# Graph layer on one core: two of four root columns of each chunk come from an on-chip lookup, and lookup codes from ScalarE

## The diff under test

Per chunk, the first LS = 2 of the 4 dinv[src] columns are looked up on the chip instead of gathered, AHEAD = 4 chunks before they are used; GpSimd gathers the other two. The codes are no longer one-hots from four VectorE comparisons of 512 but signs from four ScalarE passes of 768 (512 for dst, 256 for src); a table of differences of neighbouring degree rows, halved, replaces the table of degrees so that the sum over signs gives the same value. The lookup takes 48 matmuls a chunk instead of 32 and six selects instead of four; the src lookup has one PSUM bank for both chunk slots. The order of the steps in VectorE's and TensorE's chunk loop changes, and the transposed sums have one PSUM bank instead of two.

```diff
+LS = 2
+LW = (TPC + LS) * P
+AHEAD = 4
-        ps_ag = [ps[:, 3 + s, 0:EF] for s in range(2)]
+        ps_ag = ps[:, 3, 0:EF]
+        ps_look = [[... as before, for t in range(TPC)]
+                   + [ps[:, 4, t * LC:(t + 1) * LC] for t in range(LS)] for s in range(2)]
+        def looked(c):
+            return slice(0 if c.real() else EC, LW if c.back(-AHEAD).real() else EC)
 # sync: row codes of dst (chunk c) and of src (chunk c + 4), broadcast to all partitions
+            def rows_in(c):
+                s = c.back(-AHEAD)
+                if c.n + AHEAD >= 2:
+                    sp.wait_ge(q_hot, c.n + AHEAD - 1)
...
+            each_chunk(rows_in, 2, 0, -AHEAD)
 # scalar, sums_pass
+                if c.n < CH:
+                    act.wait_ge(q_row[c.slot], rows_landed(c))
+                    if c.n + AHEAD >= 2:
+                        act.wait_ge(q_look, c.n + AHEAD - 1)
...
+                    for i in range(LQ):
+                        ins = act.activation(l_hot[c.slot][:, i, looked(c)], l_row[:, c.slot, looked(c)], ACT.Sign,
+                                             bias=step_r[:, i:i + 1])
+                    ins.then_inc(q_hot, 1)
 # tensor, before sums_pass: the table of differences, once
+            for a in range(2):
+                for g in range(LQ):
+                    pe.matmul(ps_step[a][:, g // 2, g % 2, :], step_d[:, :], parts[:, g, a, :], start=True, stop=False)
+                    mm = pe.matmul(ps_step[a][:, g // 2, g % 2, :], (step_n if g else step_p)[:, :], parts[:, (g - 1) % LQ, a, :],
+                                   start=False, stop=True)
 # tensor, sums_pass (b = c - 1, d = c - 3)
+            def look(b, tiles):
+                for t in tiles:
+                    for g in range(LQ):
+                        for a in range(2):
+                            mm = pe.matmul(ps_look[b.slot][t], l_hot[b.slot][:, g, t * P:(t + 1) * P], steps[:, g, a, :],
+                                           start=g == 0 and a == 0, stop=g == LQ - 1 and a == 1)
+                return mm
                 ... transposes of w_x, as before ...
+                if b.real():
+                    if b.n + AHEAD >= 2:
+                        pe.wait_ge(q_sel, b.n + AHEAD - 1)
+                    mm = look(b, range(TPC))
...
                 if d.real():
                     pe.wait_ge(q_f, d.n + 1)
-                    if d.after(2):
-                        pe.wait_ge(q_v, 6 * (d.n - 1))
+                    if d.n >= 1:
+                        pe.wait_ge(q_v, 6 * (d.n - 1) + 5)
                     ... transposes of fsum ...
+                if b.back(-AHEAD).real():
+                    if b.n + AHEAD >= 1:
+                        pe.wait_ge(q_sel, b.n + AHEAD)
+                    look(b, range(TPC, TPC + LS)).then_inc(q_look, 1)
 # vector, index set-up: the six small passes of place() now run for src too
+            place(rtmp, rows[:, 7, :], rlook[0], 5)
+            place(rsorted, rscol, rlook[1], 11)
 # vector, sums_pass (m = c - 2, g = c - 4)
+                if c.real():
+                    dve.wait_ge(q_pow, RS * (d.n + AHEAD))
+                    dve.wait_ge(g_d[c.n % 4], 16 * (TPC - LS) * (c.n // 4 + 1))
+                    dve.tensor_copy(d_all[:, c.n * TPC:c.n * TPC + LS], rstds[other][:, 2 * TPC:ew]).then_inc(q_put, 1)
                 root_step(1)
                 ... w_x ...
                 root_step(2)
-                    for i in range(LQ):
-                        ins = dve.tensor_scalar(l_hot[:, c.slot, i, :], l_row[:, c.slot, :], iota_r[:, i:i + 1],
-                                                None, ALU.is_equal)
-                    ins.then_inc(q_hot, 1)
+                if g.real():
+                    ... the four v_e passes (before: after the scan and root_step(5)) ...
                 ... root steps 3 and 4, the scan, root steps 5 to 8, vc_e ...
+                    for t in range(TPC + LS):
+                        n, at_col = (m.n, lcol) if t < TPC else (m.n + AHEAD, scol)
...
+                        ins = dve.scalar_tensor_tensor(l_sel[t], iota_cf[:, 0:LC], at_col[:, tile:tile + 1],
+                                                       ps_look[m.slot][t], ALU.is_equal, ALU.mult,
+                                                       accum_out=evars[other][:, TPC + t:TPC + t + 1])
+                    ins.then_inc(q_sel, 1)
 # gpsimd
-                for t in range(TPC):
+                for t in range(LS, TPC):
                     column = c * TPC + t
                     pool.indirect_dma_start(d_all[:, column:column + 1], None, dinv_t, at(c, t)).then_inc(g_d[c % 4], 16)
```

More of the change, by code:

```diff
@@ L36 @@
 LC = CH * J // LQ
-LR = P * LQ
+LS = 2
+LW = (TPC + LS) * P
+AHEAD = 4
 EARLY = 2
@@ L84, in run_chunks, with each_chunk @@
         body(Chunk(unroll, n // unroll, n % unroll))
-def each_chunk(body, unroll, skew):
-    for n in range(CH + skew):
+def each_chunk(body, unroll, skew, first=0):
+    for n in range(first, CH + skew):
         body(Chunk(unroll, n // unroll, n % unroll))
@@ L108, in build @@
         look_t = nc.dram_tensor("look_t", (EP,), F16).ap()
+        look_s = nc.dram_tensor("look_s", (EP,), F16).ap()
         src_perm = nc.dram_tensor("src_perm", (EP, 1), I32).ap()
@@ L137, in build @@
         vc_e = sb("vc_e", [P, 2, TPC, D])
-        sm = sb("sm", [P, 64])
+        sm = sb("sm", [P, 80])
         idx = sb("idx", [P, ECH, 16], I32)
@@ L145, in build @@
         lcol = sb("lcol", [P, TILES])
+        scol = sb("scol", [P, TILES])
         iota_cf = sb("iota_cf", [P, CH * J], F16)
@@ L156, in build @@
         iota_r = sb("iota_r", [P, LQ])
+        step_r = sb("step_r", [P, LQ])
+        step_d = sb("step_d", [P, P], BF16)
+        step_n = sb("step_n", [P, P], BF16)
+        step_p = sb("step_p", [P, P], BF16)
         wx_d = sb("wx_d", [P, HC])
@@ L172, in build @@
         rwin = xT[0:ROWS, 0, 0:RE + 2].bitcast(I32)
-        rlook = rows[:, 6, :].bitcast(F16)[:, 0:RE]
+        rlook = [rows[:, 6, i * P:(i + 1) * P].bitcast(F16) for i in range(2)]
+        rscol = cT[0:ROWS, 768:768 + RE]
         rsrc = xT[0:ROWS, 0, 260:260 + RE].bitcast(I32)
@@ L198, in build @@
         parts = xT[:, 0, :].bitcast(BF16)[:, 0:LQ * 2 * LC].rearrange("p (g a b) -> p g a b", g=LQ, a=2)
-        l_hot = sq[:, :, :].rearrange("p a b -> p (a b)").bitcast(BF16).rearrange("p (s g e) -> p s g e", s=2, g=LQ)
-        l_row = cT[:, 0:EC].bitcast(F16).rearrange("p (s e) -> p s e", s=2)
-        l_sel = xT[:, 1, 0:TPC * LC].rearrange("p (t b) -> p t b", t=TPC)
+        steps = zT[:, 0, :].bitcast(F16)[:, 0:LQ * 2 * LC].rearrange("p (g a b) -> p g a b", g=LQ, a=2)
+        l_hot = [a[:, :, :].rearrange("p a b -> p (a b)").bitcast(F16)[:, 0:LQ * LW].rearrange("p (g e) -> p g e", g=LQ)
+                 for a in (sq, outb)]
+        l_row = cT[:, 0:LW].bitcast(F16).rearrange("p (s e) -> p s e", s=2)
+        l_sel = [a[:, 1, t * LC:(t + 1) * LC] for a, n in ((xT, TPC), (zT, LS)) for t in range(n)]
         halves = lambda a: [a[:, i * EC:(i + 1) * EC] for i in range(2)]
@@ L217, in build @@
         ps_w = [ps[0:D, s, :] for s in range(2)]
-        ps_ag = [ps[:, 3 + s, 0:EF] for s in range(2)]
+        ps_ag = ps[:, 3, 0:EF]
         look_bank = lambda s, t: (5, 6, 7, 2)[2 * s + t // 2]
-        ps_look = [[ps[:, look_bank(s, t), (t % 2) * LC:(t % 2 + 1) * LC] for t in range(TPC)] for s in range(2)]
+        ps_look = [[ps[:, look_bank(s, t), (t % 2) * LC:(t % 2 + 1) * LC] for t in range(TPC)]
+                   + [ps[:, 4, t * LC:(t + 1) * LC] for t in range(LS)] for s in range(2)]
+        ps_step = [ps[:, 4 + 2 * a:6 + 2 * a, 0:2 * LC].rearrange("p b (h c) -> p b h c", h=2) for a in range(2)]
         hist = ps[:, 0:2, 0:CH * J // 2]
@@ L307, in build @@
         q_ed = sem("q_ed")
+        q_put = sem("q_put")
+        q_step = sem("q_step")
         q_part = sem("q_part")
@@ L349, in x_chunk, with rows_landed @@
             return t[bass.ds(c * NCH, NCH), :].rearrange("(p j) d -> p (j d)", j=J), P
+        def looked(c):
+            return slice(0 if c.real() else EC, LW if c.back(-AHEAD).real() else EC)
+        def rows_landed(c):
+            return 16 * sum((0 <= n < CH) + (0 <= n + AHEAD < CH) for n in range(-AHEAD + (c.n + AHEAD) % 2, c.n + 1, 2))
         def settled(eng):
@@ L400, in _ @@
             sp.wait_ge(s_ri, 11)
-            sp.dma_start(look_t.rearrange("(q e) -> q e", e=RE), rlook).then_inc(s_same, 16)
-            sp.wait_ge(s_same, 48)
+            sp.dma_start(look_t.rearrange("(q e) -> q e", e=RE), rlook[0]).then_inc(s_same, 16)
+            sp.wait_ge(s_ri, 17)
+            sp.dma_start(look_s.rearrange("(q e) -> q e", e=RE), rlook[1]).then_inc(s_same, 16)
+            sp.wait_ge(s_same, 64)
             sp.wait_ge(s_attr, 32)
@@ L405, in _ @@
             sp.wait_ge(d_z, CH)
[L407 to L417, removed]
+            def rows_in(c):
[3 more added lines that the diff above has]
+                if c.real():
```

(152 more changed lines are left out.)

## What the kernel has to compute

```python
deg  = ones(N).at[src].add(1.0)
dinv = rsqrt(deg)
w    = dinv[src] * dinv[dst]
y    = segment_sum(w[:, None] * x[src], dst, N) + (dinv * dinv)[:, None] * x
x    = layernorm(x + y)
# the second layer: messages gelu(gelu([x[src], x[dst], attr] @ W_m1 + b_m1) @ W_m2 + b_m2),
# summed over src or dst rows, combined with x by two more layers, added to x, layernorm again
```

## Baseline

| what | value |
|---|---|
| measured, median | 1619.78 us |
| the profiled execution, its own time | 1622.44 us |
| its span | 1620.8 us |
| busy: TensorE / VectorE / ScalarE / GpSimd | 1008.6 / 1141.8 / 698.0 / 1209.5 us |
| 660 to 848 us: busy share of TensorE / VectorE / ScalarE; granted clock | 69% / 93% / 28%; 0.84 |
| 848 to 990 us: the same | 68% / 96% / 32%; 0.86 |
| 1106 to 1354 us (messages stage): TensorE busy share; granted clock | 96%; 0.97 |
| ScalarE pass out of PSUM, mean of one: 128 x 512 (L496) / 128 x 1024 (L519) | 595 / 1114 ns |
| starts of vc_e (L1099) in three neighbouring chunks of the sums pass | 743.58, 750.23, 757.47 us |
| starts of the four selects (L1105) of one chunk | 743.99, 744.33, 744.67, 745.01 us |

### Profiler output for the unedited kernel

The page is one execution under the profiler, slowest core; times in us unless marked ns, Lnnn a source line. Parts: engine busy times, 40 slices in busy tenths (PEclk is TensorE's granted clock), DMA queues, the critical chain, the costliest instruction groups (busy, mean ns, idle before and its releaser), DMA issues. The chain is left out here.

```text
span 1620.8 us, 23487 instructions
## 1 busy us (share of the span) xinstructions
PE 1008.6 (62%) x5753; PEld 600.2 (37%) x5753; DVE 1141.8 (70%) x3597; ACT 698.0 (43%) x1572; POOL 1209.5 (75%) x1188
## 2 busy tenths in 40 slices
PE   1992777777777775576666662004999999920000
PEld 0220344444444443466566662002555555510000
DVE  2998899999999996699999996002777777720000
ACT  1792666666666664033333333002666666610000
POOL 0787777777777777777777777777777777777775
PEclk9995899999999998778888896556999999965555
DMA  5102455555555652111111220012333333100000
GB/s 152 24 20 47 141 181 179 188 196 192 179 179 187 191 177 90 51 41 41 41 41 52 59 62 29 23 40 58 84 75 82 78 78 79 55 23 23 22 19 8
DMA packets 111479, 141.25 MB, mean 87 GB/s; under 512 B 60676, under 2 KB 71721, under 8 KB 111305
## 3 DMA queue, kind: packets, MB, share of 16 engines
q10 hardware_dynamic: 27527, 80.42, 14.5%
q0 software_dynamic: 37632, 29.82, 8.2%
q1 hardware_dynamic: 46230, 30.00, 7.3%
HBM read 77.90 MB, written 68.11 MB: 90 GB/s over the span
## 5 line engine op out<-in xcount | busy, mean ns | idle before, releaser
L1234 POOL DMA_INDIRECT x_all<-in_x_dram,idx x392 | 432.1, 1102 | 160.8 <-issue 119.2
L1254 POOL DMA_INDIRECT x1t<-x_all,idx x196 | 196.4, 1002 | 59.7 <-issue 59.1
L1279 POOL DMA_INDIRECT out_dram<-x_all,idx x196 | 195.7, 998 | 59.7 <-issue 58.8
L1244 POOL DMA_INDIRECT d_all<-dinv_t,idx x196 | 192.8, 984 | 59.8 <-issue 52.5
L1270 POOL DMA_INDIRECT x_all<-x1t,idx x196 | 190.2, 970 | 61.4 <-issue 53.2
L708 PE MATMUL ps<-xT,sq 128*128 128x196 bf16 x1568 | 185.5, 291 | 51.5 <-DVE xT L1105 47.0
L708 PEld LDWEIGHTS ps<-xT,sq 128*128 128x128 bf16 x1568 | 167.1, 115 | 64.4 <-issue 52.2
L666 PE MATMUL ps<-xT,wx_d 64*96 64x512 f32 x392 | 138.4, 641 | 38.4 <-ACT cT L508 38.4
L1146 DVE TENSOR_TENSOR_SCAN x_in<-x_in,ps 64x512 f32<-64x512 f32 x49 | 62.9, 1284 | 123.3 <-PE ps L753 120.7
L536 ACT ACTIVATE t_e<-vc_e 128x64 f32<-128x64 f32 x196 | 47.7, 244 | 235.4 <-DVE vc_e L1099 235.4
L508 ACT ACTIVATE cT<-ps,bc 96x512 f32<-96x512 f32 x196 | 123.0, 678 | 3.5 <-PE ps L666 3.4
(11 more groups left out here) (154 smaller groups left out, 2335.0 us busy)
## 6 DMA issues: line engine op xcount, KB each, us to landing
x_in<-in_x_dram ACTq DMA_DIRECT2D x48, 512.0 KB, 4.0
x1t<-x_in ACTq DMA_DIRECT2D x48, 512.0 KB, 4.7
out_dram<-outb ACTq DMA_DIRECT2D x48, 512.0 KB, 4.9
x_in<-next_t SPq DMA_DIRECT2D x49, 256.0 KB, 3.4
x_all<-in_x_dram,idx POOLq DMA_INDIRECT x392, 2.7
mask<-prev_t SPq DMA_DIRECT2D x49, 128.0 KB
cT<-look_t SPq DMA_DIRECT2D x49, 128.0 KB
d_all<-dinv_t,idx POOLq DMA_INDIRECT x196
```

The lines of the kernel that those rows point to most:

```text
L1234: pool.indirect_dma_start(x_e[:, c, t, h, :], None, x, at(c, h * TPC + t)).then_inc(g_x[c % 4], 16)
L1244: pool.indirect_dma_start(d_all[:, column:column + 1], None, dinv_t, at(c, t)).then_inc(g_d[c % 4], 16)
L1254: pool.indirect_dma_start(x1t, at(c, 2 * TPC + t), x_e[:, c, t, 1, :], None, bounds_check=N - 1, oob_is_err=False).then_inc(q_sc[c % 4], 16)
L1279: pool.indirect_dma_start(out, at(k, 3 * TPC + t), x_e[:, k, t, 0, :], None, bounds_check=N - 1, oob_is_err=False).then_inc(r_sc[n % 4], 16)
```

## Forecast, written ahead of the run

The sums pass replaces GpSimd as the limit: first masked rows at 709 us, 43 x 6.7 and a tail of 21 give 1018, last scatters 1023 instead of 1105. That 82 us saving, shaded to 76, gives 1544 us, range 1518 to 1580.

## On the chip

New time over old: 1.0848, so slower.

| | before | after |
|---|---|---|
| measured, median | 1619.3 us (4 runs, 1618.37 to 1621.16) | 1756.84 us (4 runs, 1756.53 to 1760.73) |
| ratio to before, 95% interval | | 1.0848 [1.0829, 1.0867] |
| span of the profiled execution | 1620.8 us | 1755.2 us |
| VectorE busy, 750 to 950 us | 192.75 us | 109.39 us |
| granted clock, 750 to 950 us | 0.86 | 0.80 |

The account below looks back on a forecast made before the run.

Parts of the forecast that it names:

- 98 indirect gathers of GpSimd at 1.29 us each: GpSimd's root gathers: 98 fewer, at 1.29 us each, free GpSimd 126 us earlier.
- what would set the end: Sums pass, hidden behind GpSimd with 100 us to spare, becomes the limit, as scatters wait for ScalarE's masked x1 rows.
- the first scatter: GpSimd: with 98 fewer gathers it is free for scatters near 723 us, before the change 848.9 us.
- I take 6.7 us: Sums pass: period of 6.7 us a chunk, little of the source lookup hidden, granted clock near 0.85 to 0.9.
- Four sign passes of ScalarE: ScalarE in the sums pass: four added 768-wide passes, about 0.85 us each, 3.4 us on top of some 2.
- the selects came at 0.34 us: VectorE in the sums pass: two more selections a chunk, at a pitch of 0.34 us.
- 32 matmuls took 2.89 us at the high clock: TensorE lookup: 32 matmuls take 2.88 us at the high clock; the 48 after the change take 4.3 us.
- the last masked rows: ScalarE, end of the sums pass: 709, then 43 x 6.7 and a tail of 21, giving 1018 us.
- the first masked rows: ScalarE, start of the sums pass: 709 us instead of 691.7, after about 15 us of chunks ahead and tables, 2 index set-up.
- the last scatter: GpSimd, end of the x1t scatters: last ones issued at 1023 us instead of 1105, 82 us less.
- The strongest way to end slower: Sums pass: low-clock TensorE matmuls, ScalarE passes and selections in sequence, 9 us a chunk, about 1634 us; slower in all 0.04.
- The 0.85 us of the forecast: ScalarE: one 768-wide pass takes about 0.85 us, by the profile page's 512- and 1024-wide passes.

## Looking back

### Why the prediction was wrong

**What was forecast.** 1544 us, 75 us faster: 98 indirect gathers of GpSimd at 1.29 us each would go, GpSimd would then wait for the sums pass, and that pass would take 6.7 us a chunk. Measured: 1756.8 us, 137.5 us slower, with a pass of 11.2 us a chunk.

**Right: what would set the end.** The forecast said that the pass, hidden behind GpSimd until then, would become the limit. It did: the first scatter started at 725.8 us (forecast near 723, before 848.9), and then GpSimd was idle for 320.9 us in all ahead of its scatters, 59.7 us before the change. From the first gather of the next stage to the end nothing changed (514.2 us before, 514.0 after).

**Wrong: the step "I take 6.7 us".** This is the step that failed. The forecast added up each engine's work a chunk and allowed something for hand-overs. It saw that the source lookup stands between VectorE's selects and the next transposes, but put neither the 32 dst lookup matmuls nor the transposes of the sums into that chain, because it did not follow what the scan waits for. The scan writes one of two slots of the sums, and needs the transposes that read this slot for the chunk two back. The change put these four transposes behind the 32 dst lookup matmuls. From then on one chunk is one ring: selects on VectorE, 16 source matmuls (2.79 us), transposes (0.64), 32 dst matmuls (2.89), transposes of the sums (0.46), scan and the rest of VectorE's turn. In one turn read off, TensorE's links take 6.33 us in all, as their times overlap a little, and VectorE's with the two hand-overs 4.45 us: 10.78 us; the mean of all turns is 11.20. VectorE waited 235.1 us for those transposes.

**The main cause, shown.** With only the four transposes moved back ahead of the 32 matmuls, all else of the change kept, the single bank for the transposed sums too, the kernel took 1554.9 us: 202 us less than the changed kernel, and 4.0% less than the kernel before (ratio 0.9596, interval 0.958 to 0.9612). A chunk took 6.85 us. With the order left and a third slot for the sums, so that the scan does not need the late transposes, it took 1525.5 us in one run, with 6.35 us a chunk and VectorE busy for 97% of the stretch from 750 to 950 us. Two different cuts of one link, and each turns the loss into a gain. The rival, that 48 matmuls and four 768-wide passes of ScalarE a chunk are simply too much, is refuted by both, as the volume stayed.

**Right sizes around it.** Four sign passes of ScalarE took 3.41 us a chunk (forecast 3.4), the selects came at 0.34 us, 32 matmuls took 2.89 us at the high clock. With the transposes back in place the last masked rows started at 1019 us; the forecast had 1018. That near agreement is luck in part: the first masked rows came at 703.6 us and not at 709, and a chunk took 6.85 us and not 6.7, two misses of 5 and 6 us that cancel; the last scatter was issued at 1031 us and not at 1023. So the 6.7 us comes near a kernel with another order than the one that was made. In the changed kernel the first masked rows were ready only at 717.3 us. Most of that is the ring again and not the start: ScalarE's first sign pass waited as long for the output stores, whose buffer the codes share (17.9 us here, 18.1 us with the transposes back), and the scan of the second chunk was only 2.5 us later (681.7 against 679.2 us).

**The clock was a follower.** The strongest way to end slower that the forecast named was TensorE at the low clock with its matmuls, ScalarE's passes and the selects one after another, 9 us a chunk and 1634 us. One after another was right for TensorE and the selects, but ScalarE's passes were no link, and the 32 dst matmuls ran mostly at the high clock. The granted clock (a mean over a stretch, 1.0 being 2.4 GHz and 0.5 being 1.2 GHz) did fall, from 0.86 to 0.80 between 750 and 950 us, but along with the waits: TensorE stood idle for 4.45 us ahead of the 16 source matmuls, which then took 2.79 us. With the transposes back it idled 1.66 us, the same 16 took 1.53 us and the clock was 0.99. So the ring cost more than the matmuls that were put into it. The pass was 4.35 us a chunk longer than with the transposes back (11.20 against 6.85): about 2.9 of it are the 32 matmuls at the high clock, and 1.26 the source matmuls at the low one. The 0.2 us left are no more than what turns like the one near 1178 us add, in which the 32 matmuls took 3.90 us too; this split is read off single turns and is an estimate. The Trainium skill, TensorE: Matmul & The Clock Gate, section What's actually happening, says that the clock gate goes by how busy the array has been lately; the traces agree: in the same 200 us a clock of 0.80 with 121 us of matmul time, 0.86 with 136 (the kernel before) and 0.99 with 151.

**The source lookup is a link too, but not to be moved at will.** It has a single PSUM bank, so it waits for the selects of the turn. Moving it a turn later without moving the transposes took 1735.1 us (one run): the ring kept nearly its length, 10.7 us a chunk. Moving both took 1631.6 us, 77 us worse than the transposes alone, with 8.55 us a chunk. The trace shows another ring there: the transposes of the sums wait for VectorE's passes that read the previous ones, as both use a single bank; the source lookup stands behind the transposes; ScalarE's sign passes wait for this lookup, and its squares, which VectorE needs to begin the next turn, stand behind the signs in the same queue.

What stays open: whether a second bank for the source lookup would help further, and whether a second bank for the transposed sums would open the ring of the kernel in which both were moved. Neither was tried.

### What to carry to other kernels

When a change reorders one engine's loop, follow every wait of the other engines that the moved instruction ends, waits for the reuse of a buffer above all: 0.46 us of transposes, issued behind 2.9 us of matmuls and not ahead of them, cost 202 us here. A sum of work per engine gives the period only if no ring of waits runs through several engines in one turn; list the ring, add it up, and compare it with the busiest engine. Where the consumer's slot is the link, one more buffer can be worth more than a better order (1525.5 us, one run, against 1554.9).

### What the runs showed of the hardware

The same 16 matmuls of 128 x 196 took 2.5 to 2.8 us after waits of 4.4 to 4.8 us, in every turn of the changed kernel from 706 to 1175 us. With the transposes of the sums back in place they took 1.53 or 1.54 us after waits of 1.6 to 2.0 us, in 40 of the 41 turns from 700 to 990 us, and 2.43 us in the other one. So idle time of TensorE was paid twice, once as a wait and once in the matmuls behind it. A sign pass of ScalarE over 128 x 768 in f16 took 0.92 us by itself, and four in a row took 3.41 us, so the passes start 0.83 us apart ((3.41 - 0.92)/3). The 0.85 us of the forecast, interpolated between f32 passes out of PSUM of 512 and 1024 columns, lies between the two.
